# Per-clip work of a mixture-of-experts kernel reordered: tap sums moved to TensorE, some VectorE operands moved to PSUM, the first expert tiles moved ahead of the last ranks, and the tile loop of TensorE written out

### What does this kernel compute?

```python
def _L0_conv_ref(x, W_weight):            # 4 heads, 5 taps over the 8 frames of a clip
    ...
    w_logits = jnp.einsum('tbc,oc->tbo', xt, W_weight).reshape(T, B, H, K)
    weights = jax.nn.softmax(w_logits, axis=-1)
    xpad = jnp.pad(xt, ((PAD_L, 0), (0, 0), (0, 0)))
    windows = jnp.stack([xpad[k:k + T] for k in range(K)], axis=-1)
    win = windows.reshape(T, B, H, R, K)
    out = jnp.einsum('tbhrk,tbhk->tbhr', win, weights).reshape(T, B, c)
    ...
def _moe_forward(x, Wr, W1, W2):          # D = 128, F = 512, E = 8, TOP_K = 2
    ...
    probs = jax.nn.softmax(xf @ Wr, axis=-1)
    w, idx = jax.lax.top_k(probs, TOP_K)
    gates = jnp.zeros((n, e), xf.dtype).at[jnp.arange(n)[:, None], idx].add(w)
    def body(acc, expert):
        w1, w2, g = expert
        h = jax.nn.gelu(xf @ w1, approximate=False)
        return (acc + g[:, None] * (h @ w2), None)
    ...
x = x + _L0_conv_ref(_ln_c(x), L0_conv_W_weight)
t = _to_tokens(x)
t = t + _L0_ffn_ref(_ln_t(t), L0_ffn_Wr, L0_ffn_W1, L0_ffn_W2)
x = _from_tokens(t, x)
```

### Which lines change?

Seven things are changed.

- For clips 1 to 3 the products of all five taps go to TensorE as they are, and it sums 60 groups for each clip where it summed 42. The two VectorE sums (L733, L741) stay only for clip 0.
- `tap_weights` leaves its last result in PSUM (`ps_k`) and `rsqrt` in `route` its last result in PSUM (`ps_y2`), so the products and the multiply of line 759 read one operand from PSUM.
- Centred pixels and centred tokens share a ring of three PSUM banks with common semaphores, where each had two.
- TensorE sums tap 0 ahead of the last pixel rounds of a clip, and tap 1 behind them.
- For the last clip TensorE turns three tiles and does two first layers ahead of `ranks`; ScalarE copies the turned tiles ahead of `halves` and does two gelus ahead of `second_rows`.
- The low half of the second weights (`weight_rest(1, ...)`) is made ahead of the last `route` instead of behind the last `place`.
- TensorE's loop over the tiles is written out (56 tiles in a row); those of the other engines stay loops.

```diff
@@ -58,6 +58,14 @@
 NC = -(-J0 // 2)
 CR = [[(j, min(2, jn - j)) for j in range(0, jn, 2)] for jn in JN]
 PIECE = 2 * PX
+PASS = {4: 0, 3: 1, 0: 2, 1: 3, 2: 4}
+PASS0 = {4: 0, 3: 1, 2: 2}
+
+
+def handed(n):
+
+    return len(PASS0) + TAPS * (n - 1) if n else 0
+
 TAPG = {k: J1 - 2 * (TAPS - 1 - k) for k in range(TAPS)}
 
 
...
@@ -203,11 +211,20 @@
         yq = [[yb[2 * h + q] for q in range(2)] for h in range(HALVES)]
 
         ps = ctx.enter_context(nc.psum_tensor("ps", [C, 8, 512], F32))
-        ps_a = [ps[0:P1, i, 0:3 * (HK + C)] for i in range(2)]
+        RING = (0, 1, 6)
+        ps_a = [ps[0:P1, i, 0:3 * (HK + C)] for i in RING]
         ps_b = [ps[:, 2 + i, 0:PIECE] for i in range(4)]
-        ps_x = [ps[0:P2, 6 + i, 0:2 * (C + E)] for i in range(2)]
-        ps_r = ps[0:P2, 6, 2 * (C + E):2 * (C + E) + HIST * E]
-        ps_w = ps[:, 7, 2 * (C + E):2 * (C + E) + 2]
+        ps_x = [ps[0:P2, i, 0:2 * (C + E)] for i in RING]
+        ps_k = ps[0:P1, 7, 0:J1 * HK].rearrange("p (j k) -> p j k", k=HK)
+        ps_r = ps[0:P2, 7, J1 * HK:J1 * HK + HIST * E]
+        ps_y2 = ps[0:P2, 7, J1 * HK + HIST * E:J1 * HK + HIST * E + J2]
+        ps_w = ps[:, 7, 500:502]
+        A_ROUNDS, C_ROUNDS = [(0, NA), (NA, 2 * NA)], []
+        for n in range(CLIPS):
+            at = max(A_ROUNDS[-1][1], C_ROUNDS[-1][1] if C_ROUNDS else 0)
+            C_ROUNDS.append((at, at + len(CR[n])))
+            if n + 2 < CLIPS:
+                A_ROUNDS.append((at + NC, at + NC + NA))
         ps_t = [ps[:, 5 * k, 0:MT].bitcast(F16) for k in range(2)]
         ps_h = [ps[:, 1 + 2 * k:3 + 2 * k, :] for k in range(2)]
         ps_y = [[ps[:, 6 + k, u * C:(u + 1) * C] for u in range(SUB)] for k in range(2)]
...
@@ -429,6 +448,14 @@
                     "p (j q w) -> p j q w", q=2, w=2 * ROW)
                 act.wait_ge(s_lo, n + 1)
                 nc.scalar.copy(r16[:, 0:JN[n], 1, 0:2 * C], r16[:, 0:JN[n], 0, 0:2 * C]).then_inc(s_rowc, 1)
+
+            def keep_turned(i, r):
+                act.wait_ge(s_T, i + 1)
+                nc.scalar.copy(xT[r % TURNED], ps_t[r % 2]).then_inc(s_xTc, 1)
+
+            def gelu(i, k):
+                act.wait_ge(s_F1, i + 1)
+                nc.scalar.activation(ps_h[k], ps_h[k], ACT.Gelu, scale=zscale[:, 0:1]).then_inc(s_gelu, 1)
 
             pixels(0, 0, NA)
             pixels(1, 0, 2)
...
@@ -442,30 +469,24 @@
                 tokens(n)
                 if n + 2 < CLIPS:
                     pixels(n + 2, 0, 2)
+                if n == CLIPS - 1:
+                    for i in range(AHEAD):
+                        keep_turned(i, i)
                 halves(n, n % 2)
                 if n + 2 < CLIPS:
                     pixels(n + 2, 2, 3)
                 gates_exp(n, n % 2)
                 if n + 2 < CLIPS:
                     pixels(n + 2, 3, NA)
+                if n == CLIPS - 1:
+                    for i in range(2):
+                        gelu(i, i)
                 second_rows(n, n % 2)
                 if n == CLIPS - 2:
                     act.wait_ge(s_wsc, 1)
                     for k, (wf, hi) in enumerate(((w1f, w1hi), (w2f, w2hi))):
                         nc.scalar.activation(hi[:], wf, ACT.Copy, scale=wscale[:, k:k + 1]).then_inc(s_whi, 1)
 
-            def keep_turned(i, r):
-                act.wait_ge(s_T, i + 1)
-                nc.scalar.copy(xT[r % TURNED], ps_t[r % 2]).then_inc(s_xTc, 1)
-
-            def gelu(i, k):
-                act.wait_ge(s_F1, i + 1)
-                nc.scalar.activation(ps_h[k], ps_h[k], ACT.Gelu, scale=zscale[:, 0:1]).then_inc(s_gelu, 1)
-
-            keep_turned(0, 0)
-            for i in range(2):
-                keep_turned(i + 1, i + 1)
-                gelu(i, i)
             with act.Fori(0, ITERS) as it:
                 for r in range(UN):
                     i = it * UN + r
...
@@ -490,24 +511,24 @@
             def pixels(n, r0, r1):
 
                 for r in range(r0, r1):
-                    g = n * NA + r
+                    g = A_ROUNDS[n][0] + r
                     j0, nj = AR[r]
                     if n == 0 and r == 0:
                         pe.wait_ge(s_x0, 16)
                     if r == (2 if n == 0 else 0):
                         pe.wait_ge(s_xl[n], 16)
-                    if g >= 2:
-                        pe.wait_ge(s_ak, g - 1)
+                    if g >= 3:
+                        pe.wait_ge(s_rdk, g - 2)
                     for j in range(nj):
-                        ins = nc.tensor.matmul(ps_a[r % 2][:, j * (HK + C):(j + 1) * (HK + C)],
+                        ins = nc.tensor.matmul(ps_a[g % 3][:, j * (HK + C):(j + 1) * (HK + C)],
                                                x1_all[:, n, (j0 + j) * P1:(j0 + j + 1) * P1], centre[:, 0:HK + C],
                                                start=True, stop=True)
-                    ins.then_inc(s_a, 1)
+                    ins.then_inc(s_rd, 1)
 
             def sum_taps(n, k, g0, g1):
 
                 if g0 == 0:
-                    pe.wait_ge(s_pr, 3 * n + {4: 1, 3: 2, 2: 3}[k])
+                    pe.wait_ge(s_pr, handed(n) + (PASS if n else PASS0)[k] + 1)
                     if k == TAPS - 1:
                         if n:
                             pe.wait_ge(s_x1, 4 * n)
...
@@ -517,25 +538,22 @@
                 shift = 2 * (TAPS - 1 - k)
                 for g in range(g0, g1):
                     j = g + shift
-                    last = (j < 2 and k == 4) or (2 <= j < 4 and k == 3) or k == 2
+                    last = (k, j) in ((3, 3), (2, 7), (2, 11), (2, 15))
                     ins = nc.tensor.matmul(ps_b[j // 4][:, (j % 4) * P1:(j % 4 + 1) * P1], P[k][:, g, :], ident[0:P1, 0:P1],
-                                           start=False, stop=(last and j % 4 == 3))
-                    if last and j % 4 == 3:
+                                           start=False, stop=last)
+                    if last:
                         ins.then_inc(s_b, 1)
 
             def tokens(n):
                 for r, (j0, nj) in enumerate(CR[n]):
-                    g = n * NC + r
+                    g = C_ROUNDS[n][0] + r
                     pe.wait_ge(s_x1, -(-P2 * (n * J0 + j0 + nj) // PIECE))
-                    if r == 0 and n:
-                        pe.wait_ge(s_rkr, n)
-                    if g >= 2:
-                        pe.wait_ge(s_xt, g - 1)
+                    pe.wait_ge(s_rdk, g - 2)
                     for j in range(nj):
-                        ins = nc.tensor.matmul(ps_x[g % 2][:, j * (C + E):(j + 1) * (C + E)],
+                        ins = nc.tensor.matmul(ps_x[g % 3][:, j * (C + E):(j + 1) * (C + E)],
                                                x1_flat[:, (n * J0 + j0 + j) * P2:(n * J0 + j0 + j + 1) * P2], centre[:, HK:],
                                                start=True, stop=True)
-                    ins.then_inc(s_cx, 1)
+                    ins.then_inc(s_rd, 1)
 
             def ranks(n, b):
                 pe.wait_ge(s_msk, n + 1)
...
@@ -563,14 +581,17 @@
                     if n + 2 < CLIPS:
                         pixels(n + 2, 2, 3)
                     sum_taps(n + 1, 3, 0, 7)
-                ranks(n, n % 2)
                 if n == 1:
+                    pe.wait_ge(s_msk, n + 1)
                     pe.wait_ge(s_wsum, 2)
                     nc.tensor.matmul(ps_w, ones[:], wsum[:], start=True, stop=True).then_inc(s_wtot, 1)
                 if n + 1 < CLIPS:
+                    ranks(n, n % 2)
                     sum_taps(n + 1, 3, 7, TAPG[3])
+                    sum_taps(n + 1, 0, 0, TAPG[0])
                     if n + 2 < CLIPS:
                         pixels(n + 2, 3, NA)
+                    sum_taps(n + 1, 1, 0, TAPG[1])
                     sum_taps(n + 1, 2, 0, TAPG[2])
 
 
...
@@ -615,8 +636,8 @@
                 ins.then_inc(s_F2, 1)
 
             pe.wait_ge(s_tab, 2)
-            pe.wait_ge(s_wlo, 2)
-            pe.wait_ge(s_idx, CLIPS)
+            pe.wait_ge(s_wlo, 1)
+            pe.wait_ge(s_rdk, C_ROUNDS[-1][1])
             first = experts(0, AHEAD - 1)
             for i in range(AHEAD):
                 if i == 2:
...
@@ -624,8 +645,11 @@
                 turn(i, i, 0)
                 if i:
                     up(i - 1, i - 1, first[i - 1])
+            ranks(CLIPS - 1, (CLIPS - 1) % 2)
+            pe.wait_ge(s_idx, CLIPS)
+            pe.wait_ge(s_wlo, 2)
             pe.wait_ge(s_tab, 5)
-            with pe.Fori(0, ITERS) as it:
+            for it in range(ITERS):
                 w = experts(it * UN, UN + AHEAD - 1)
                 for r in range(UN):
                     i = it * UN + r
...
@@ -668,15 +692,15 @@
 
             TT, TS, STT, RED = nc.vector.tensor_tensor, nc.vector.tensor_scalar, nc.vector.scalar_tensor_tensor, nc.vector.tensor_reduce
 
-            def rsqrt(v, y, u, eps):
+            def rsqrt(v, y, u, eps, out=None):
 
                 then(TS(v, v, eps, None, ALU.add))
```

(70 more changed lines are left out.)

### What does the profiler show before the change?

The page is one execution under the profiler, slowest core; times in us unless marked ns, Lnnn a source line. Parts: engine busy times, 40 slices in busy tenths (PEclk is TensorE's granted clock), DMA queues, the critical chain, the costliest instruction groups (busy, mean ns, idle before and its releaser), DMA issues.

```text
span 401.5 us, 9330 instructions
## 1 busy us (share of the span) xinstructions
PE 297.1 (74%) x2960; PEld 274.7 (68%) x2961; DVE 303.7 (76%) x496; ACT 217.6 (54%) x530; POOL 233.7 (58%) x234
## 2 busy tenths in 40 slices
PE   2859995697775563059993969999999889993361
PEld 2739995596765563048993859998999779993240
DVE  0199799899999984989885439898898939893491
ACT  1984175483652735436773537776777647773000
POOL 8000000787788787787777777777777636665000
PEclk9965598577659556559998789999999989998565
DMA  8960000111111136215112333333333312100999
GB/s 260 361 170 2 0 2 0 46 42 47 47 35 46 46 87 154 74 38 155 57 55 63 102 98 103 104 99 100 105 104 98 95 46 73 46 32 7 350 382 223
DMA packets 39110, 39.73 MB, mean 99 GB/s; under 512 B 6112, under 2 KB 32098, under 8 KB 39088
## 3 DMA queue, kind: packets, MB, share of 16 engines
q1 hardware_dynamic: 28624, 21.77, 19.3%
q0 software_dynamic: 7232, 13.10, 9.8%
q10 hardware_dynamic: 3232, 4.59, 3.6%
HBM read 22.08 MB, written 18.27 MB: 100 GB/s over the span
## 4 chain that ended last, share of the span: by engine, by line
PE 42%; DVE 29%; issue 11%; ACT 6%; DMA 5%; POOL 4%; POOLq 0%; SPq 0%; ACTq 0%; DVEq 0%
DVE pr L720 6%; PE ps L521 6%; PE ps L599 5%; PE ps L601 5%; PE ps L600 5%; PE ps L613 5%; PE ps L612 5%; PE ps L614 5%; POOL expert_rows L340 4%; PE ps L588 3%; ACT junk L380 3%; DVE xh L759 2%; DMA big<-expert_rows 2%; DVE x_all L935 2%; DMA convw<-in_L_ffn_Wr 1%
## 5 line engine op out<-in xcount | busy, mean ns | idle before, releaser
L314 POOL DMA_INDIRECT slot_rows<-rows,idx x98 | 116.1, 1184 | 89.2 <-DVE idx L810 59.6
L340 POOL DMA_INDIRECT expert_rows<-pr,xa x112 | 108.9, 972 | 45.2 <-issue 36.8
L911 DVE TENSOR_SCALAR pr<-ps,hscale 128x1024 f16<-128x1024 f32 x57 | 73.2, 1284 | 37.9 <-PE ps L614 35.8
L463 ACT ACTIVATE ps<-ps,zscale 128x1024 f32<-128x1024 f32 x58 | 63.1, 1088 | 31.4 <-PE ps L601 31.0
L612 PE MATMUL ps<-w2hi,pr 128*128 x448 | 79.6, 222 | 0.0
L613 PE MATMUL ps<-w2lo,pr 128*128 x448 | 79.5, 221 | 0.0
L614 PE MATMUL ps<-w2hi,pr 128*128 x448 | 79.5, 221 | 0.0
L913 DVE SCALAR_TENSOR_TENSOR pr<-ps,hscale,pr 128x1024 f16<-128x1024 f32 x57 | 73.2, 1284 | 2.0
L599 PE MATMUL ps<-pr,w1hi 128*128 128x256 f16 x232 | 65.8, 283 | 1.3 <-DVE pr L913 1.0
L521 PE MATMUL ps<-ident,pr 98*128 98x98 f32 x336 | 60.0, 360 | 9.0 <-DVE pr L741 9.0
L601 PE MATMUL ps<-pr,w1lo 128*128 128x256 f16 x232 | 65.7, 283 | 0.0
(11 more groups left out here) (141 smaller groups left out, 423.7 us busy)
## 6 DMA issues: line engine op xcount, KB each, us to landing
xa<-slot_rows SPq DMA_DIRECT2D x59, 130.0 KB, 2.2
big<-expert_rows SPq DMA_DIRECT2D x9, 448.0 KB, 7.4
x_all<-in_x SPq DMA_DIRECT2D x3, 784.0 KB, 13.9
big<-in_L_ffn_W ACTq DMA_DIRECT2D x1, 2048.0 KB, 12.7
out<-x_all SPq DMA_DIRECT2D x4, 490.0 KB, 8.5
expert_rows<-pr,xa POOLq DMA_INDIRECT x112, 2.2
slot_rows<-rows,idx POOLq DMA_INDIRECT x98, 2.6
out<-x_all SPq DMA_DIRECT2D x3, 392.0 KB, 9.6
```

What stands on the lines that cost most here:

```text
L314: nc.gpsimd.indirect_dma_start(slot_dram, bass.IndirectOffsetOnAxis(idx[b][:, j, q:q + 1], 0), rows[b][:, j, q, :], None).then_inc(s_sc[b] ...
L340: nc.gpsimd.indirect_dma_start(y_dram, bass.IndirectOffsetOnAxis(xg[r][:, u, C:C + 1].bitcast(U32), 0), ysb[r][:, u, :], None, bounds_chec ...
L463: nc.scalar.activation(ps_h[k], ps_h[k], ACT.Gelu, scale=zscale[:, 0:1]).then_inc(s_gelu, 1)
L911: TS(hi, ps_h[k], hscale[:, 0:1], None, ALU.mult).then_inc(s_hh, 1)
```

### How long did it take before?

| what | value |
|---|---|
| median of 3 runs | 401.44 us |
| the profiled execution's own time, its span | 403.35 us, 401.5 us |
| mean granted TensorE clock | 0.806 of full speed |
| busy: TensorE, VectorE, ScalarE, GpSimd | 297.1, 303.7, 217.6, 233.7 us |
| GpSimd scatters of line 314 | 98, busy 116.1 us, mean 1184 ns; idle between two 0.30 us |
| VectorE sum of taps 0 and 1 (L733), of these and tap 2 (L741) | 1225 ns, 1492 ns, four of each |
| TensorE, window 40 to 70 us, 70 to 100, 100 to 125 | busy 26.12 of 30, 22.96 of 30, 20.26 of 25; clock 0.76, 0.70, 0.68 |
| TensorE, window 220 to 300 us, 300 to 360 | busy 73.77 of 80, 56.30 of 60; clock 0.95, 0.97 |

### What was expected?

GpSimd's back-to-back scatters were taken to hold tile 14, with VectorE setting the pace once GpSimd catches up. 401.4 - 4 (scatters) - 4 (loop) = 393.4 us; expected 393.5 us, range 386 to 401.

### Did it help?

New time over old: 0.9764, so faster.

The kernel after takes 393.47 us (median of 4 runs, 392.71 to 394.58), against 402.0 us for the kernel before in the same comparison; the ratio is 0.9764 with a 95% interval of 0.9732 to 0.9795. The profiled execution took 393.21 us with a span of 391.4 us, 10.1 us under the span of before.

The account below looks back on a forecast made before the run.

Parts of the forecast that it names:

- first tiles ahead of the last ranks: Start of the tile stage: making only the first tiles and low half of w2 earlier ends in a longer wait at tile 14.
- the scatters, put at 4 us: GpSimd's scatters: about 4 us come through before it catches up with clip 2's slot numbers; then VectorE sets its pace.
- The step before it: GpSimd's 98 scatters: PSUM operands and dropped sums give back perhaps 10 of 22 us of stretching; some 7 us stay.
- the loop, put at 4 us: TensorE's tile loop: writing it out attacks three gaps of 8.6 us at its turns; about 4 us estimated.
- The feared other side: TensorE can't hide 18 more groups per clip, slot numbers some 4 us late, GpSimd runs dry: 405 us; slower given 0.11.
- the eight groups of tap 0: TensorE's tap sums: tap 0's eight groups now stand ahead of the last pixels, costing nearly 3 us.

### Why the forecast of 393.5 us was right, and where its terms were not

**The main cause.** The kernel became faster mainly because the last of GpSimd's 98 scatters, which every tile from tile 14 on needs, ended 7.25 us earlier (207.67 against 214.92 us), and tile 14 was turned 7.4 us earlier. A second, smaller part is TensorE's written-out loop, behind tile 14: 2.7 us in the traces, 2.2 us when it was the only edit.

The scatters end earlier mainly because they are no longer held up by VectorE. Two operands of VectorE, one of its products and one of the multiply in the route, moved from SBUF to PSUM. With these two operands and the ring of banks alone on the kernel before, the ratio was 0.9839 (0.9782 to 0.9897) and the last scatter ended 5.0 us earlier. With the two operands alone put back into SBUF in the kernel after, the ratio rose from 0.9764 to 0.9837 and the last scatter ended 3.3 us later, while the slot numbers of clip 2 even came 0.6 us earlier. Before, three scatters took 2.95, 1.64 and 2.23 us beside four products with both inputs in SBUF; beside the same products with one input in PSUM they took 0.95 or 0.96 us, and a product took the same 1.75 us on average. The Trainium skill, "SBUF — State Buffer", section "Who interferes with whom", says that a VectorE instruction with two SBUF inputs contends with a GpSimd instruction that reads SBUF, and one with at most one SBUF input outside the two-port modes does not. The traces agree, for the operands moved out and for the operands moved back. No run parts the operand of the products from that of the route's multiply; in the trace before, the scatters beside that multiply took 1.36, 1.36 and 2.41 us, and none was held beside it after.

The rest of the scatters' gain is not the operands'. With them back in SBUF the last scatter still ended 4.0 us earlier than before. VectorE's dropped sums do part of that: with those sums put back into the kernel after, the first scatter started at 69.27 us instead of 68.11 and the last one ended 1.7 us later, though the time did not change beyond its interval.

**Why it reaches the end of the kernel.** Tiles 0 to 13 come from the rows of the first two clips, and tile 14 needs every scatter. In seven of the eight traces TensorE waited for that tile, for 0.8 to 7.5 us, and turned it 6.2 to 6.4 us after the last scatter ended (214.92 and 221.30 us before, 207.67 and 213.90 after, 210.93 and 217.20 with the operands in SBUF); in the eighth, with the first tiles put back, TensorE came there 0.7 us later than that by itself. So what moves the end of the scatters moves tile 14 by as much. What comes behind the last scatter took 181.4 to 186.7 us in the eight traces, and TensorE's loop makes about 2 us of that spread; the rest is not explained.

**Right: first tiles ahead of the last ranks win nothing.** The forecast said that they, and the low half of the second weights made earlier, end in a longer wait. With both put back the wait ahead of tile 14 fell from 3.76 to 0.28 us and the ratio was 0.9736 against 0.9764, the same within the intervals.

**Right in kind, too small in size: the scatters, put at 4 us.** The step said that GpSimd is "several scatters behind" at the slot numbers of clip 2 and that 4 us come through before it catches up. It was 6.8 us behind (142.57 against 135.73 us), and that could have been counted in the timeline: 24 scatters for each clip make the 49th the first of clip 2. The 49th started 6.4 us earlier, 0.8 us after its slot numbers, and the last one ended 7.25 us earlier. GpSimd did then run dry, for 5.65 us, and the slot numbers of clip 2 were only 0.4 us earlier, as forecast: from here VectorE's and TensorE's chain sets the pace. The step before it, that perhaps 10 of the 22 us of stretching would be given back, was near: the scatters were busy 12.6 us less.

**Right in kind, too large in size: the loop, put at 4 us.** The step took half of the three gaps of 8.6 us. Written out alone it gave 2.2 us (ratio 0.9946, 0.9916 to 0.9976), since a gap of 3.1 us stays at two of the turns. The Trainium skill, "Runtime: NRT & Kernel Launch", section "Instruction fetch mechanics", says that a taken branch out of the present fetch window stalls the engine while straight code is streamed; what was saved fits that, as the first gap, 3.95 us, became 3.13 us in the trace, but no run shows the fetches themselves. The remaining 3.1 us are not the branch of TensorE's own loop, which is gone. The expert numbers are still loaded at these places, but no run took them away, so that is argued and not shown.

**The two errors partly cancelled, and that is luck.** Some 3.3 us too little for the scatters and 1.8 us too much for the loop leave a forecast that is closer than its terms were: 8.0 us where the medians have 8.5 us (402.0 to 393.47 us) and the two traces 10.1 us. That 393.5 us was met to the tenth is luck too, as the forecast counted from 401.4 us and the kernel before took 402.0 us in the comparison. The traces have the whole gain as 7.4 us up to tile 14 and 2.7 us behind it.

**The feared other side did not come.** The danger named was that 18 more groups of tap sums for each clip make the slot numbers some 4 us late; they came 1.9 us earlier at clip 1 (99.30 against 101.20 us) and 0.4 us earlier at clip 2. The way to the last pixels did get longer: 15 groups in 6.07 us where 7 took 3.15 us in clip 2, and 3.43 us where 7 took 2.37 us in clip 1. So the eight groups of tap 0, forecast at nearly 3 us, cost 2.9 us in clip 2 and 1.1 us in clip 1, where the granted clock was 1.00 between 60 and 70 us and had been 0.83. VectorE's dropped sums paid for it: with VectorE's sums back the slot numbers of clip 2 came 1.1 us later, and the ratio was 0.9784, no different within the intervals. It stays a near thing: in a run of the kernel after with only TensorE's loop put back the clock was 0.63 there, the 15 groups took 6.56 us, the slot numbers of clip 2 came 3.4 us later, and GpSimd's last scatter 2.2 us later.

### What carries over to other kernels?

When GpSimd issues transfers back to back and something late waits for the last of them, look at the spread of their durations: a long one beside an instruction of VectorE with two SBUF inputs may be paid for at the end, and moving one of these inputs to PSUM took it away here at no cost to VectorE (1748 against 1751 ns for a product). Then count how far GpSimd stands behind the engine that feeds it, since that backlog is what can be won before the feeding engine sets the pace. Work that an in-order engine does ahead of a wait for another engine wins nothing until that wait is gone: here the wait was still 3.76 us long.

### What did the runs show of the hardware that was not expected?

- The making of the low half of a set of weights (128x4096, 4.5 us on VectorE, one float32 and one float16 input, both in SBUF) holds a single scatter for 4.03 us and 5.12 us. These two are 7.2 us of the 9.9 us of stretching that the kernel after still has (98 times the difference of the mean, 1056 ns, and an undisturbed one, some 955 ns); no run tried to take them away.
- The kernel after and the same kernel with TensorE's loop put back have the same instructions up to the tiles, and their traces differ there by the granted clock of TensorE: 0.63 against 1.00 of full speed between 60 and 70 us, 6.56 against 3.43 us for the same 30 matmuls, and slot numbers of clip 1 that are 3.9 us apart (103.20 and 99.30 us). The four runs with the loop put back (392.69 to 397.41 us) spread by more than the effect that they were to measure; the loop's worth is read from the tile stage and from the kernel before with the loop alone written out. Whether the clock was that low in all of the slower runs is not known, as one was profiled.
- The gaps at the turns of the tile loop alternate: 3.95, 0.98 and 3.71 us with the loop, 3.13, 0.30 and 3.06 us written out. What makes the middle one short stays open.
